# Picking node rows with one-hot products: five parts of five places and two pairs of banks, for two parts of thirteen and four single banks

### What is the reference?

```python
# layer 1, after x = _layernorm(x + two graph convolutions)
w = relu(edgefeats @ fnet_w1 + fnet_b1) @ fnet_w2 + fnet_b2
W = w.reshape(-1, nc, nc)
for _ in range(2):
    xj = hx[edge_src]                        # the node rows that are picked
    m = einsum('ei,eio->eo', xj, W)
    agg = segment_sum(m, edge_dst, num_segments=n_nodes)
    agg = agg * inv_deg[:, None]
    hx = _gru_cell(agg, hx, gru_w_ih, gru_w_hh, gru_b_ih, gru_b_hh)
# then x = _layernorm(x + hx)
```

### What does the change do?

`KEYS, LOWS` go from 2 and 13 to 5 and 5: a node's l is split into a part a of 5 and one of 5 places, so that 5 x 5 covers the 25 values with no empty place. For each tile VectorE makes five one-hot matrices in place of two, and TensorE does 5 x 3 products of 80 columns in place of 2 x 3 of 208. The picked tiles of a chunk go to two banks of four tiles each (four banks of two tiles before), and there are two such pairs, one for even and one for odd chunks; the handshake between TensorE and VectorE goes by halves of a chunk and reaches two chunks back. VectorE multiplies 4 tiles at once (320 elements) twice, and reduces 128x640 elements in place of 128x1664. The preparation of the keys and of the low places is adapted, and the clearing of the table's 26th place falls away.

```diff
@@ -25,8 +25,9 @@
 POOL_T = (6, 6)
 PE_MAX = CH - min(POOL_T)
 POOL_MAX = max(POOL_T)
-PAIRS = (PE_MAX + 1) // 2
-KEYS, LOWS = 2, 13
+HALVES = 2
+HALF = (PE_MAX + 1) // 2
+KEYS, LOWS = 5, 5
 EC = PE_MAX * P
 WIN = 7
 SLOTS = CH * WIN
...
@@ -171,7 +172,7 @@
         bank = [psum[i // 2][:, (i % 2) * 512:(i % 2) * 512 + 512] for i in range(8)]
         adj_sum = [bank[u][:, 0:LS * W].rearrange("p (l n) -> p l n", n=W) for u in range(PER)]
         mlp_bank, base_bank, xw_bank, count_bank = bank[4:6], bank[4:6], bank[6], bank[7]
-        sum_bank, slot_bank, place_bank, pick_bank = bank[0:2], bank[2], bank[3], bank[4:8]
+        sum_bank, slot_bank, place_bank, pick_bank = bank[0:2], bank[2], bank[3], (bank[4:6], bank[6:8])
 
         tables = [None] + [nc.dram_tensor(f"table_dram{k}", [P, NT * FEAT], f32).ap() for k in range(1, 5)]
         rows = [None] + [t.rearrange("p (t f) -> (p t) f", f=FEAT) for t in tables[1:]]
...
@@ -290,12 +291,11 @@
             for c in range(ECHUNKS - 2, ECHUNKS):
                 step(c, c % 2, c // 2 + 1)
 
-        def pairs_until(g, c):
-            return c * PAIRS + g * (CHUNKS * PAIRS)
-
-        def pair_count(s, j):
-            own = (CH - POOL_T[s] + 1) // 2
-            return 1 if j // 2 < own - 1 else 1 + PAIRS - own
+        def halves_until(g, c):
+            return c * HALVES + g * (CHUNKS * HALVES)
+
+        def halves(s):
+            return (0, 0, HALF), (1, HALF, CH - POOL_T[s])
 
         def later(c, n):
             return not isinstance(c, int) or c >= n
...
@@ -549,12 +549,12 @@
             nc.vector.tensor_copy(dst_f, dst_i).then_inc(dst_ready, 1)
             link(nc.vector.tensor_copy(src_f, gidx[:, :]))
 
-            def over_128(to, what, link):
-                link(nc.vector.tensor_scalar(to, what, -63.5, 1.0 / P, ALU.add, ALU.mult))
+            def over(to, what, by, link):
+                link(nc.vector.tensor_scalar(to, what, (1 - by) / 2, 1.0 / by, ALU.add, ALU.mult))
                 link(nc.vector.tensor_scalar(to, to, 12582912.0, None, ALU.add))
                 link(nc.vector.tensor_scalar(to, to, -12582912.0, None, ALU.add))
 
-            over_128(l_f, src_f, link)
+            over(l_f, src_f, P, link)
             link(nc.vector.scalar_tensor_tensor(src_f, l_f, -float(P), src_f, ALU.mult, ALU.add))
             nc.vector.tensor_copy(src_h[:, :], src_f)
             nc.vector.scalar_tensor_tensor(gidx[:, :], src_f, float(NT), l_f, ALU.mult, ALU.add)
...
@@ -662,7 +662,7 @@
             def make_key_hot(g, c, s, r, n):
                 dve.wait_ge(key_row_in[r], (n + g * SLOT_USES[r]) * 16)
                 if later(c, 2):
-                    dve.wait_ge(pick_done, pairs_until(g, c) - PAIRS)
+                    dve.wait_ge(pick_done, halves_until(g, c) - HALVES)
                 w = (CH - POOL_T[s]) * P
                 for a in range(KEYS):
                     last = nc.vector.tensor_scalar(key_hot[s][:, a * EC:a * EC + w], key_row[r][:, 0:w], keys[:, a:a + 1], None, ALU.is_equal)
...
@@ -688,17 +688,17 @@
                     dve.wait_ge(xsrc_ready, c + g * CHUNKS)
                 if g == 0:
                     dve.wait_ge(low_ready, c + 1)
-                mine = CH - POOL_T[s]
-                for j in range(0, mine, 2):
-                    m = min(2, mine - j)
-                    dve.wait_ge(pick_done, pairs_until(g, c) + (j // 2 + 1))
-                    low = low_hot[:, ds(c * PE_MAX + j, m), 0:LOWS]
+                for h, j0, j1 in halves(s):
+                    dve.wait_ge(pick_done, halves_until(g, c) + (h + 1))
+                    low = low_hot[:, ds(c * PE_MAX + j0, j1 - j0), 0:LOWS]
                     nc.vector.tensor_tensor(
-                        picked[:, j:j + m, :, :], pick_bank[j // 2][:, 0:m * LOWS * FEAT].rearrange("p (j f b) -> p j f b", j=m, f=FEAT),
-                        low.rearrange("p j (o b) -> p j o b", o=1).to_broadcast([P, m, FEAT, LOWS]), ALU.mult
-                    ).then_inc(picked_low, pair_count(s, j))
-                dve.wait_ge(picked_low, pairs_until(g, c) + PAIRS)
-                nc.vector.tensor_reduce(xsrc[r][:, POOL_T[s]:CH, :], picked[:, 0:mine, :, :], AX.X, ALU.add).then_inc(xsrc_ready, 1)
+                        picked[:, j0:j1, :, :],
+                        pick_bank[s][h][:, 0:(j1 - j0) * LOWS * FEAT].rearrange("p (j f b) -> p j f b", b=LOWS, f=FEAT),
+                        low.rearrange("p j (o b) -> p j o b", o=1).to_broadcast([P, j1 - j0, FEAT, LOWS]), ALU.mult
+                    ).then_inc(picked_low, 1)
+                dve.wait_ge(picked_low, halves_until(g, c) + HALVES)
+                nc.vector.tensor_reduce(xsrc[r][:, POOL_T[s]:CH, :], picked[:, 0:CH - POOL_T[s], :, :], AX.X, ALU.add
+                                        ).then_inc(xsrc_ready, 1)
 
             def split(of, to, left, made, link):
                 link(nc.vector.tensor_copy(to(0), of))
...
@@ -790,15 +790,15 @@
 
                             dve.wait_ge(flat_in, 16)
                             link_fast(nc.vector.tensor_copy(key_f, key_f.bitcast(i32)))
-                            over_128(key_p, key_f, link_fast)
+                            over(key_p, key_f, P, link_fast)
                             link_fast(nc.vector.scalar_tensor_tensor(key_f, key_p, -float(P), key_f, ALU.mult, ALU.add))
-                            link_fast(nc.vector.tensor_scalar(key_p, key_p, float(LOWS), float(P), ALU.is_ge, ALU.mult))
-                            nc.vector.tensor_tensor(key_f16, key_f, key_p, ALU.add).then_inc(keys_made, 1)
+                            over(key_p, key_p, LOWS, link_fast)
+                            nc.vector.scalar_tensor_tensor(key_f16, key_p, float(P), key_f, ALU.mult, ALU.add).then_inc(keys_made, 1)
                             dve.wait_ge(sources_in, 16)
                             link_fast(nc.vector.tensor_copy(key_p, key_p.bitcast(i32)))
-                            over_128(key_f, key_p, link_fast)
-                            link_fast(nc.vector.tensor_scalar(key_p, key_f, float(LOWS), float(LOWS), ALU.is_ge, ALU.mult))
-                            link_fast(nc.vector.tensor_tensor(low_f, key_f, key_p, ALU.subtract))
+                            over(key_f, key_p, P, link_fast)
+                            over(key_p, key_f, LOWS, link_fast)
+                            link_fast(nc.vector.scalar_tensor_tensor(low_f, key_p, -float(LOWS), key_f, ALU.mult, ALU.add))
                         for k, (b, t0, t1) in enumerate(GCN_BANKS):
                             dve.wait_ge(gcn_done, (ph - GCN1) * 3 + k + 1)
                             last = nc.vector.tensor_reduce(y[:, t0:t1, :], bank[b][:, 0:(t1 - t0) * 3 * FEAT]
...
@@ -859,7 +859,6 @@
                     nc.vector.tensor_scalar(stat[:, :, :], count[:, :, :], 1.0, None, ALU.max)
                     nc.vector.tensor_scalar(var[:, :, :], count[:, :, :], 1.0, None, ALU.add).then_inc(sqrt_in, 1)
                     dve.wait_ge(sqrt_out, 1)
-                    nc.vector.memset(table_all[:, NT:KEYS * LOWS, :], 0.0)
                     link(nc.vector.reciprocal(dinv[:, :, :], var[:, :, :]))
                     link(nc.vector.reciprocal(inv_deg[:, :, :], stat[:, :, :]))
                     link(nc.vector.tensor_tensor(table, y[:, :, :],
...
@@ -990,16 +989,16 @@
 
             def pick(g, c, s):
                 pe.wait_ge(key_hot_ready, c + (1 + g * CHUNKS))
-                for j in range(CH - POOL_T[s]):
-                    if j % 2 == 0 and later(c, 1):
-                        pe.wait_ge(picked_low, pairs_until(g, c) + (j // 2 + 1 - PAIRS))
-                    to = pick_bank[j // 2][:, (j % 2) * LOWS * FEAT:(j % 2 + 1) * LOWS * FEAT]
-                    for a in range(KEYS):
-                        for k in range(3):
-                            last = mm(to, key_hot[s][:, a * EC + j * P:a * EC + (j + 1) * P], parts[:, k, a, :, :],
-                                      start=(a == 0 and k == 0), stop=(a == KEYS - 1 and k == 2))
-                    if j % 2 == 1 or j == CH - POOL_T[s] - 1:
-                        last.then_inc(pick_done, pair_count(s, j))
+                for h, j0, j1 in halves(s):
+                    if later(c, 2):
+                        pe.wait_ge(picked_low, halves_until(g, c) + (h + 1 - 2 * HALVES))
+                    for j in range(j0, j1):
+                        to = pick_bank[s][h][:, (j - j0) * LOWS * FEAT:(j - j0 + 1) * LOWS * FEAT]
+                        for a in range(KEYS):
+                            for k in range(3):
+                                last = mm(to, key_hot[s][:, a * EC + j * P:a * EC + (j + 1) * P], parts[:, k, a, :, :],
+                                          start=(a == 0 and k == 0), stop=(a == KEYS - 1 and k == 2))
+                    last.then_inc(pick_done, 1)
 
             def window_sums(g, c, s, r, n):
                 if later(c, 2):
```

### Where does the old version spend its time?

One profiled execution on the slowest core, in us unless ns is written; L12 is line 12 of the kernel. 1 busy time (PEld: TensorE's weight loads), 2 busy tenths in 40 slices (PEclk: granted clock), 3 DMA queues, 4 the chain that ended last, 5 costly groups with the idle time before them and its releaser, 6 DMA issues.

```text
span 1527.0 us, 64441 instructions
## 1 busy us (share of the span) xinstructions
PE 1372.5 (90%) x25998; PEld 1213.4 (79%) x25999; DVE 1154.3 (76%) x1955; ACT 294.4 (19%) x762; POOL 776.4 (51%) x700
## 2 busy tenths in 40 slices
PE   2787776768999999999999997999999999999994
PEld 2555554658988889889988986899999899999984
DVE  8999997457877777778877765877887776778862
ACT  1667666000111101111111111011111100111111
POOL 0000000017777666667766612877777766667720
PEclk9999999778988888889988875898999888899985
DMA  2222222122222222222222111222222222222200
GB/s 59 82 85 82 80 85 78 44 67 47 60 58 57 53 48 56 56 52 60 59 57 56 46 34 41 59 61 56 60 68 59 56 45 56 56 57 57 70 11 7
DMA packets 75867, 87.03 MB, mean 57 GB/s; under 512 B 18487, under 2 KB 60304, under 8 KB 75792
## 3 DMA queue, kind: packets, MB, share of 16 engines
q1 hardware_dynamic: 53520, 80.19, 17.7%
q0 software_dynamic: 22272, 5.75, 4.9%
HBM read 71.26 MB, written 14.60 MB: 56 GB/s over the span
## 4 chain that ended last, share of the span: by engine, by line
PE 78%; ACT 7%; DVE 6%; issue 5%; ACTq 2%; POOL 1%; DVEq 0%; DMA 0%; SPq 0%; POOLq 0%
PE psum L999 40%; PE psum L1015 14%; PE psum L1029 12%; ACT arena L453 7%; PE psum L987 2%; PE psum L1030 2%; PE psum L1037 2%; PE psum L1120 1%; ACTq L446 1%; DVE rings L627 1%; PE psum L1018 1%; PE psum L975 1%; POOL arena L425 1%; PE psum L926 1%; PE psum L969 1%
## 5 line engine op out<-in xcount | busy, mean ns | idle before, releaser
L425 POOL DMA_INDIRECT arena<-table_dram,arena x696 | 776.2, 1115 | 688.8 <-DVE arena L660 442.8
L999 PE MATMUL psum<-rings,arena 128*128 128x208 bf16 x5568 | 638.8, 286 | 7.2 <-DVE arena L668 5.7
L999 PEld LDWEIGHTS psum<-rings,arena 128*128 128x128 bf16 x5568 | 577.4, 111 | 53.6 <-issue 9.0
L696 DVE TENSOR_TENSOR arena<-psum,arena 128x416 f32<-128x416 f32 x464 | 265.2, 589 | 134.4 <-PE psum L999 130.0
L1015 PE MATMUL psum<-arena 128*32 128x28 f32 x12992 | 244.5, 201 | 12.4 <-DVE arena L723 10.0
L1015 PEld LDWEIGHTS psum<-arena 128*32 128x32 f32 x12992 | 214.4, 109 | 44.7 <-issue 33.3
L723 DVE TENSOR_TENSOR arena<-arena 128x1568 f32<-128x1568 f32 x116 | 207.9, 1793 | 23.3 <-issue 11.5
L471 ACT ACTIVATE arena<-psum 128x392 f32<-128x392 f32 x116 | 57.7, 498 | 870.1 <-PE psum L1018 870.1
L1018 PE MATMUL psum<-arena 128*16 128x7 f32 x3248 | 221.5, 170 | 0.9
L701 DVE TENSOR_REDUCE arena<-arena 128x128 f32<-128x1664 f32 x116 | 218.8, 1886 | 4.0
L1018 PEld LDWEIGHTS psum<-arena 128*16 128x16 f32 x3248 | 189.1, 97 | 4.8 <-issue 3.2
(11 more groups left out here) (152 smaller groups left out, 718.4 us busy)
## 6 DMA issues: line engine op xcount, KB each, us to landing
arena<-keys_dram SPq DMA_DIRECT2D x116, 256.0 KB, 3.5
arena<-hidden_dram SPq DMA_DIRECT2D x116, 224.0 KB
hidden_dram<-fresh SPq DMA_DIRECT2D x68, 192.0 KB, 1.9
arena<-table_dram,arena POOLq DMA_INDIRECT x696, 2.5
edges_sb<-in_edge_t SPq DMA_DIRECT2D x68, 78.0 KB
table_dram<-rings SPq DMA_DIRECT2D x4, 200.0 KB, 1.9
fresh<-in_dst SPq DMA_DIRECT2D x1, 408.0 KB
gidx<-in_src SPq DMA_DIRECT2D x1, 408.0 KB
```

Source lines behind the costliest of these rows:

```text
L425: pool.indirect_dma_start(out=xsrc[r][:, j, :], out_offset=None, in_=rows[ph], in_offset=bass.IndirectOffsetOnAxis(ap=idx[r][:, j:j + 1], ...
L696: nc.vector.tensor_tensor(picked[:, j:j + m, :, :], pick_bank[j // 2][:, 0:m * LOWS * FEAT].rearrange("p (j f b) -> p j f b", j=m, f=FEAT) ...
L999: last = mm(to, key_hot[s][:, a * EC + j * P:a * EC + (j + 1) * P], parts[:, k, a, :, :], start=(a == 0 and k == 0), stop=(a == KEYS - 1 a ...
```

### What were the times without the change?

| | |
|---|---|
| median of three executions | 1537.39 us (1527.71 to 1546.34) |
| profiled execution, its own time | 1528.83 us |
| its span, mean granted TensorE clock | 1527.0 us, 0.875 |
| TensorE products busy | 1372.5 us, 90% |
| VectorE busy | 1154.3 us, 76% |
| GpSimd busy | 776.4 us, 51% |
| products of `pick` (128x208), x5568 | 638.8 us busy, 286 ns each |
| products of `window_sums`, x12992 and x3248 | 244.5 and 221.5 us busy |
| products of `slot_sums`, x928 | 186.6 us busy |
| VectorE's multiply in `pick_low`, x464 | 265.2 us, 589 ns each |
| VectorE's reduce in `pick_low`, x116 | 218.8 us, 1886 ns each |
| VectorE's product in `widen`, x116 | 207.9 us, 1793 ns each |
| chain that ended last | PE 78%, of it `pick` 40% |

### Faster or slower?

The kernel now needs 7.2% more time.

The changed kernel takes 1626.14 us (median of 4, 1621.19 to 1629.4) against 1532.55 us of the kernel before in the same comparison: a ratio of 1.0717, 95% interval 1.0576 to 1.0858. The profiled execution took 1623.54 us, its span is 1621.7 us for 1527.0, 94.7 us more.

A forecast was written before the change was run, and what follows sets the result against it. TensorE was taken to bound both graph stages. Shorter picking bursts give 17 us over 116 chunks; gathers held up 0.1 to 0.3 us a chunk leave about 10 us: 1527 us, between 1492 and 1566 us.

The forecast's parts named there:

- the widest term: TensorE's clock: its mix of the two burst lengths, 4.39 and 6.04 us, may shift either way with the new rhythm.
- This smaller step: TensorE's picking burst: 9,600 columns for 9,984 at 0.44 ns a column, 4.22 us for 4.39.
- The claim that the weight load stays hidden: TensorE's picking products: 80 columns need 33.3 ns at full clock, more than the convolution's 26.5 ns a product.
- the gain of 17 us over 116 chunks: TensorE's picking bursts: 0.15 us taken off per chunk for the shorter burst.
- the mechanism: VectorE and GpSimd: longer comparisons hold up gathers by 0.1 to 0.3 us a chunk.
- The rival: GpSimd: gathers limit at 8.9 us a chunk, TensorE waits, about 1572 us; slower by over 1% had chance 0.30.
- the finer handshake gains nothing: Bank handshake between TensorE and VectorE: no gain, since the products hardly wait before.

### Why was the prediction wrong?

The forecast was 1527 us, within 1492 to 1566, most likely a little faster. The measurement is 1626 us for 1533, outside the range and on the other side.

**The main cause is the size of TensorE's loop body, a term that the sum did not have.** By the page of the profile, a chunk of the kernel before has 48 picking products and 152 others, each with a weight load: 400 instructions, 1,600 in the body of four chunks. The changed one has 120 and 152: 544, or 2,176 in the body. The first was fetched once and ran from what the engine kept (0.97 MB on the instruction queue), the second was fetched again at its turns: 3.70 MB more over 24 turns, at most 154 KB each, as the chunks outside the loop have grown too. While that went on TensorE stood still, 3.9 to 4.9 us at each of the 11 returns to the start of the loop in the first round, in the second 0.5 to 2.2 us at a time: 69 us of such standstill for 7, or 62 of the 94.7 us by which the profiled execution grew. With the body cut to two chunks and every short product kept, the changed kernel took 1536.2 us, and the kernel before with the same cut took 1534.8: of the 94 us between the medians, 1.4 are left. (For a body that is the same for every chunk, the window sums of both read other numbers from one fixed place.) With the chunks written out, without any back edge, the changed kernel took 1597.8 us and still stood still for 33 us.

The Trainium skill, page "Runtime: NRT & Kernel Launch", section "Instruction fetch mechanics", gives TensorE's instruction memory as 2,048 instructions, refilled in blocks of 16 KiB, and says that a taken branch to a place outside a window of two such blocks stops the engine until it is fetched. With the 2,048 the traces agree: bodies of 800, 1,088 and 1,600 products and loads moved 0.66 to 0.97 MB, those of 2,176 and 3,200 moved 4.67 and 3.42 MB. With a window of two blocks they don't: by the same section of the Trainium skill that is 512 instructions, and bodies of 800 to 1,600 weren't fetched again. The same section of the Trainium skill also says that kernels prefer full unrolling for that reason. The measurement decides otherwise here: written out the changed kernel was 62 us slower than with a loop that fits (60 us above the kernel before timed beside it, for 7).

**The share of slow bursts was named as the widest term, and it grew.** A burst is the run of one chunk's picking products. The prediction said that the mix of bursts at full and at partly lower clock might shift either way. In the second round 27 of 55 bursts shown whole ran at the full clock before and 11 of 55 after; at 1.6 us between a burst of either kind, 16 bursts are worth 26 us, which with 9 us more standstill is the 35 us of that round. Part of it belongs to the stops: after six of the eleven long stops the clock stayed at 0.50 for another 5 to 6 us, that burst took 7.0 to 7.2 us and the next one 4.41; after the other five it was 0.50 for 2.5 to 3 us, the burst took 5.7 to 6.0 us and the next one 5.9 to 6.0. With loops of two chunks the share is nearly the same with short and with long products (31 of 111, 32 of 110), so the products aren't what lowers it. But the kernel before, merely written out, fell to 9 of 109 with 8 us of standstill. What picks the share is open.

**A burst of 120 products was to take 4.22 us; it took 4.41, against 4.39 before.** This smaller step failed too, to price products by columns alone: 4.41 us / 120 = 36.8 ns each, where 0.44 ns a column gives 35.2. Columns fell by 4%, the price of a column rose about as much. The claim that the weight load stays hidden fits so far as only 1.6 ns a product came on top; what those are made of isn't shown. With the clock partly down a burst is 5.99 us for 6.04. So the gain of 17 us over 116 chunks was never there, and even with a body that fits the change makes no difference.

**VectorE and GpSimd: the mechanism was right and cost nothing.** Five comparisons for two were to hold up the gathers by 0.1 to 0.3 us a chunk; 1148 ns for 1115 is 0.2 us in six. The rival, that gathers become the limit at 8.9 us a chunk (six gathers, six gaps and 0.3 us add up to 8.8), is refuted by five comparisons in the kernel before, with nothing else changed: a gather took 1157 ns and the kernel 1507 us, not slower than 1538 in that comparison. That the finer handshake gains nothing held too, since picking products of the kernel before waited 7.2 us in all.

Left open: why a refetch costs 4.5 us a turn in the first round and at most 2.2 us at a time in the second, for the same number of instructions, and why it is at most 1.2 us at a turn in the kernel before with a loop body of eight chunks. The short products use up 240 instructions in 4.4 us where the long ones use 96, which fits with the last, not with the first.

### What carries over to other kernels?

Before splitting a matrix product into more and shorter ones inside a hardware loop, count the instructions of the loop body on that engine, weight loads included, and compare the instruction queue's bytes before and after: a body that no longer fits shows there at once, as 4.67 MB for 0.97. If it doesn't fit, shorten the body rather than write it out. And don't count on a few per cent fewer columns where the number of products rises 2.5-fold: here 4% fewer columns took 4.41 us for 4.39.

### What did the runs show of the hardware that was not expected?

- Idle time of TensorE named "issue" at the same place of every loop turn, 4.69 us in one of them, is the refetch of the loop; no semaphore or operand shows in it.
- Streaming a program cost more where its instructions were denser: written out, the chunks with 120 short products had 33 us of standstill, those with 48 long ones 8 us, at 4.33 and 3.24 MB.
- In a slow burst the clock falls inside the burst: in the kernel before, between 1048.3 and 1057.3 us, it was 0.96, then 0.50 in three rows of 1 us, then 0.83 and 1.00, with the engine busy throughout. So a full train of products did not keep the full clock here (start and end, length, busy time, clock, DMA share, GB/s):

```profile
1048.30:1049.30 1.00, 1.00 (x13) 0.96 0.84 273
1049.30:1050.30 1.00, 1.00 (x9) 0.50 0.34 88
1050.30:1051.30 1.00, 1.00 (x8) 0.50 0.14 21
1051.30:1052.30 1.00, 1.00 (x8) 0.50 0.00 0
1052.30:1053.30 1.00, 1.00 (x11) 0.83 0.10 8
1053.30:1054.30 1.00, 1.00 (x14) 1.00 0.07 8
```

- Executions of one kernel differ with their mean granted clock: the kernel before spread from 1498.95 us (0.892) to 1557.23 us (0.861) over 19 executions, so a difference of 1% here says little without it.
